# Expert kernel with attention: the end of phase one in an order of its own, and the expert rows weighed on VectorE

## Chip, core and metric

One core of a Trainium2 chip runs one program. The metric is its device time in microseconds (us), the median of the runs shown. The engines are TensorE (PE in the profile, its weight loads PEld), VectorE (DVE), ScalarE (ACT), GpSimd (POOL) and SyncE (SP), which issues plain DMAs.

## What is computed

```python
x = x + tanh(g_xattn) * attention(layernorm(x), ctx)        # 16 heads of 32, 128 keys
y = layernorm(x)
logits = y @ router_w.T + router_b                           # 16 experts, top 2
gates = softmax(top-2 logits)
slot = expert * 640 + place in token order                   # capacity 640 per expert
h = gelu(rows @ w1[e] + b1[e])                               # 512 -> 2048
expert_out = h @ w2[e] + b2[e]                               # 2048 -> 512
out = x + tanh(g_ffn) * sum over kept slots of gate * expert_out
```

There are 4096 tokens of 512 numbers, all in float32. A product is made of three TensorE products of high and low parts.

## The kernel before

**Phase one** handles 8 groups (g = 0 to 7) of 512 tokens, four tiles of 128 rows each. A step has eight slots; the table SLOTS says which product stands in which slot and how many steps it lags behind, and the table SIDE does the same for VectorE's small work. Scores and softmax of group g are in step g; the output products ("O", one per tile, 12 matmuls, function project) of group g in step g + 1; the choice of experts and the placing of group g (functions choose and place, in 3 and 5 parts) in steps g + 1 and g + 2. So behind the last scores there are steps 8 and 9, in which only the lagging work runs. All products but scores and turned probabilities pass through a ring of two PSUM banks (work_filled, work_drained): a product waits until ScalarE or VectorE has drained the one two before.

For each tile VectorE adds the attention output to the row (residual, L1287), takes statistics (L1203), means, the inverse root in a seed and three rounds (L1216 to L1229), and normalises (L1235) into xn2, which TensorE turns (L932) for the router. The tiles x2 (three) and xn2 (two) are buffers used in turn; SyncE stores them to HBM (out and xn_dram). place ends in dest and entry (L1375 to L1380): slot number, token and weight. GpSimd writes them to the slot table in eight indirect DMAs per group (scatter, L580), waits until they have landed (scattered) and then frees the buffers (entry_free, L602), for which VectorE waits in the fifth part of place. Scatters of group g stand in step g + 3, those of group 7 in step 10 on GpSimd alone. SyncE, behind its last store, loads the first eight weight matrices (L532, L533). GpSimd then reads the table (L620) and gathers five tiles of rows (L626), and TensorE turns them (L1021).

**Phase two** loops over 16 experts. TensorE multiplies up (L842 to L844) and down (L1067 to L1069) in pairs of hidden units, u = 0 to 15; ScalarE makes high parts and gelu, VectorE low parts (h_l, L1532; w_l, L1511 and L1517). At the end of an expert VectorE adds the bias b2 to five tiles of rows in PSUM (add_bias, L1551, into y_sb); GpSimd multiplies each by the weights of its slots (L646, into y_w) and adds it to out with an indirect DMA (L649); when all five have landed it frees y_sb. The arms ARMS choose how many rows an expert has, in steps of 64.

## Time and profile before

| what | us |
|---|---|
| median of 3 runs (1994.7 to 1996.33) | 1995.24 |
| the profiled execution's own time | 1995.34 |
| its span in the trace | 1993.4 |
| TensorE busy | 1849.2 (93%) |
| VectorE busy | 1225.7 (61%) |
| ScalarE busy | 1136.8 (57%) |
| GpSimd busy | 637.1 (32%) |

The share of an engine is an average over phases. Phase one and its end reach to 548.5 us, the experts to 1965.5 us; the stretches have to be read apart. A wait is put down to the instruction that released it.

### The profile page before, as it was taken

Reading aid. Unit: us, or ns where it says so; the run is one execution under the profiler, and the core shown is the slowest. Engines: PE = TensorE matmul, PEld = TensorE weight load, DVE = VectorE, ACT = ScalarE, POOL = GpSimd, SP = SyncE. Lnnn points to the kernel's source line nnn. Section 1 sums busy time; section 2 is a strip of 40 time slices with the busy share of each in tenths; the row PEclk is TensorE's granted clock in tenths of the full one; section 3 lists DMA queues with packets and bytes.
Section 4 is the critical chain, followed back from the end, with each engine's and each line's share of the span. In section 5 each row is a group of like instructions: output and inputs, shape, how many; then the busy total and the mean of one; then the engine's idle time right before and its main releaser. Section 6 shows DMA issues by size and latency. Waiting matters only on the chain.

```text
span 1993.4 us, 31254 instructions
## 1 busy us (share of the span) xinstructions
PE 1849.2 (93%) x9682; PEld 1558.9 (78%) x9683; DVE 1225.7 (61%) x3176; ACT 1136.8 (57%) x2438; POOL 637.1 (32%) x430
## 2 busy tenths in 40 slices
PE   6899999996299999999999999999999999999994
PEld 4677777774197889889988988888888888997893
DVE  6578888865366554674486357665646565449533
ACT  3777777773166544574475457665555555448442
POOL 0332555553413140333053122522315041205403
PEclk8999999998599999999999999999999999999997
DMA  6022221112434342354255326534435263426512
GB/s 227 22 85 85 74 84 49 62 64 80 143 117 131 138 108 98 102 183 121 89 150 145 112 78 195 163 97 152 130 119 155 89 163 95 113 82 200 142 47 26
DMA packets 83990, 225.06 MB, mean 113 GB/s; under 512 B 12577, under 2 KB 13217, under 8 KB 83954
## 3 DMA queue, kind: packets, MB, share of 16 engines
q1 hardware_dynamic: 63042, 181.18, 26.0%
q0 software_dynamic: 20912, 43.42, 11.3%
q8 instruction: 20, 0.33, 0.1%
q14 instruction: 16, 0.13, 0.0%
HBM read 184.04 MB, written 40.52 MB: 113 GB/s over the span
## 4 chain that ended last, share of the span: by engine, by line
PE 79%; DVE 9%; issue 5%; ACT 3%; POOL 2%; DMA 1%; DVEq 0%; POOLq 0%; SPq 0%; ACTq 0%
PE banks L842 14%; PE banks L844 13%; PE banks L843 13%; PE banks L1067 10%; PE banks L1068 10%; PE banks L1069 10%; ACT prob L685 2%; PE banks L1021 2%; PE banks L904 1%; PE banks L1052 1%; PE banks L1053 1%; PE banks L916 1%; DVE stats L1203 1%; DVE x L1287 1%; DMA slot_table<-entry,dest 1%
## 5 line engine op out<-in xcount | busy, mean ns | idle before, releaser
L1532 DVE TENSOR_TENSOR h_l<-h_f,h_h 128x768 fp32r<-128x768 f32 (+2 forms) x272 | 254.3, 938 | 552.7 <-ACT h_h L798 552.0
L797 ACT ACTIVATE h_f<-banks,b_cur 128x768 f32<-128x768 f32 (+2 forms) x272 | 235.5, 866 | 462.6 <-PE banks L844 462.2
L842 PE MATMUL banks<-xT_h,w_h 128*128 128x384 f32 (+4 forms) x1344 | 446.0, 332 | 9.5 <-issue 6.3
L844 PE MATMUL banks<-xT_h,w_l 128*128 128x384 f32 (+4 forms) x1344 | 443.6, 330 | 0.0
L843 PE MATMUL banks<-xT_l,w_h 128*128 128x384 f32 (+4 forms) x1344 | 443.0, 330 | 0.0
L646 POOL TENSOR_SCALAR y_w<-y_sb,tab_cur 128x512 f32<-128x512 f32 x80 | 182.2, 2277 | 809.1 <-DVE y_sb L1551 809.1
L1067 PE MATMUL banks<-w_h,h_h 128*128 128x512 f32 x896 | 354.5, 396 | 6.5 <-DVE h_l L1532 6.2
L1068 PE MATMUL banks<-w_l,h_h 128*128 128x512 f32 x896 | 350.8, 392 | 0.0
L1069 PE MATMUL banks<-w_h,h_l 128*128 128x512 f32 x896 | 349.6, 390 | 0.0
L842 PEld LDWEIGHTS banks<-xT_h,w_h 128*128 128x128 f32 x1344 | 254.3, 189 | 39.3 <-issue 12.1
L843 PEld LDWEIGHTS banks<-xT_l,w_h 128*128 128x128 f32 x1344 | 254.5, 189 | 16.5
L844 PEld LDWEIGHTS banks<-xT_h,w_l 128*128 128x128 f32 x1344 | 254.6, 189 | 10.4
L787 ACT ACTIVATE w_h<-raw_w 128x512 fp32r<-128x512 f32 x258 | 163.0, 632 | 131.1 <-PE banks L1069 95.7
L798 ACT ACTIVATE h_h<-banks,b_cur 128x768 fp32r<-128x768 f32 (+2 forms) x272 | 233.4, 858 | 0.0
L685 ACT ACTIVATE prob<-banks,nmax 128x128 f32<-128x128 f32 x512 | 180.3, 381 | 44.3 <-DVE nmax L1266 43.8
L586 POOL TENSOR_TENSOR prob<-prob,rinv 128x1024 f32<-128x1024 f32 x64 | 121.4, 1897 | 258.4 <-DVE rinv L1274 258.4
L1067 PEld LDWEIGHTS banks<-w_h,h_h 128*128 128x128 f32 x896 | 168.6, 188 | 38.3 <-DVE h_l L1532 7.8
L1069 PEld LDWEIGHTS banks<-w_h,h_l 128*128 128x128 f32 x896 | 168.3, 188 | 36.5
L1068 PEld LDWEIGHTS banks<-w_l,h_h 128*128 128x128 f32 x896 | 168.7, 188 | 27.6
L1517 DVE TENSOR_TENSOR w_l<-raw_w,w_h 128x512 fp32r<-128x512 f32 x258 | 176.6, 685 | 11.5 <-ACT w_h L787 11.1
L1511 DVE TENSOR_TENSOR w_l<-raw_w,w_h 128x512 fp32r<-128x512 f32 x258 | 176.2, 683 | 0.2 <-ACT w_h L775 0.2
L775 ACT ACTIVATE w_h<-raw_w 128x512 fp32r<-128x512 f32 x258 | 162.6, 630 | 11.3 <-DVEq L1505 11.3
(165 smaller groups left out, 2749.0 us busy)
## 6 DMA issues: line engine op xcount, KB each, us to landing
raw_w<-in_w SPq DMA_DIRECT2D x258, 512.0 KB, 4.1
out_rows<-x SPq DMA_DIRECT2D x37, 256.0 KB, 2.9
x_sb<-in_x SPq DMA_DIRECT2D x8, 1024.0 KB, 6.3
xr<-in_x SPq DMA_DIRECT2D x8, 1024.0 KB, 8.2
xn_rows<-xn SPq DMA_DIRECT2D x32, 256.0 KB, 2.1
b_sb<-in_b SPq DMA_DIRECT2D x16, 256.0 KB, 4.4
xg<-xn_rows,tab_next POOLq DMA_INDIRECT x85, 4.1
xn_rows<-x SPq DMA_DIRECT2D x5, 256.0 KB
```

The costliest lines, as they stand in the source:

```text
L646: pool.tensor_scalar(y_w[:, i, :], y_sb[:, i, :], tab_cur[:, i, 1:2].bitcast(F32), None, ALU.mult).then_inc(y_weighted, 1)
L685: ins = act.activation(prob[:, j % 2, h, :], psum[:, 2 * (j % 2) + bank, (h % HQ) * KEYS:(h % HQ + 1) * KEYS], ACT.Exp, bias=nmax[:, j % 2 ...
L797: act.activation(h_f[:, u % 2, cols], h_filling(u)[:, cols], ACT.Gelu, bias=bias)
L798: return act.activation(h_h[:, u % 2, cols], h_filling(u)[:, cols], ACT.Gelu, bias=bias)
L842: pe.matmul(dst, ah, bh, start=(i == 0), stop=False)
L843: pe.matmul(dst, ah, bl, start=False, stop=False)
L844: ins = pe.matmul(dst, al, bh, start=False, stop=(i == n - 1))
L1067: pe.matmul(y, hh, wh, start=first, stop=False, skip_group_check=not first)
L1068: pe.matmul(y, hh, wl, start=False, stop=False, skip_group_check=not first)
L1069: ins = pe.matmul(y, hl, wh, start=False, stop=True, skip_group_check=not first)
L1517: dve.tensor_tensor(w2_l[:, n], raw2[:, r, n * D:(n + 1) * D], f32(w2_h[:, n]), ALU.subtract).then_inc(w2_split, 1)
L1532: return dve.tensor_tensor(h_l[:, u % 2, cols], h_f[:, u % 2, cols], f32(h_h[:, u % 2, cols]), ALU.subtract)
```

## The change

Steps 8 and 9 are no longer run from the tables on TensorE, ScalarE and VectorE; their work is written out by itself. GpSimd keeps its steps 8 and 9, and scatters group 7 behind them.

- TensorE: all eight PSUM banks are used apart from each other. The output products of group 7 are made in two halves, heads of contexts 0 and 1 first (all four tiles), contexts 2 and 3 later, accumulated in banks 0 to 3.
- VectorE: the residual goes back into xr in place, the normalised rows into x_sb, four tiles at once; group 6 is placed (parts 3 to 5) behind the four normalised tiles. Group 7's entries have tiles of their own, last_dest and last_entry, with no wait for entry_free.
- SyncE stores those four tiles.
- Experts: VectorE multiplies the bias row by the slot weights (weigh_bias, five tiles, behind units 8 to 12) and at the end does the product with the weights and the sum in one instruction, into y_w; GpSimd only issues the DMAs. The bias row is loaded behind the first pair of weights.

```diff
+        PV_BANK = {1: 5, 2: 6, 3: 7}
+        BLOCK_BANK = {G - 2: 4, G - 1: 0}
...
 # SyncE
+            def store_last(g):
+                for t in range(TPG):
+                    sp.wait_ge(end_output_drained, t + 1)
+                    sp.dma_start(out[...], xr[:, t, :]).then_inc(x2_stored[min(t % 3, 1)], 16)
+                for t in range(TPG):
+                    sp.wait_ge(xn2_ready, g * TPG + t + 1)
+                    sp.dma_start(xn_dram[...], x_sb[:, t, :]).then_inc(xn2_stored[t % 2], 16)
...
-                    if pair == NRAW:
+                    if pair == 0:
                         sp.dma_start(b2_sb[:], b2[...].broadcast_to([P, D])).then_inc(b2_loaded, 16)
 # GpSimd
-            for g in range(LOOP[1], ITERATIONS + 1):
+            for g in range(LOOP[1], ITERATIONS):
                 step(g)
+            for t in range(TPG):
+                scatter(G - 1, t, last_dest, last_entry)
+            pool.wait_ge(scattered, G * (16 * 2 * TPG))
...
-                    wait_apart(pool, y_biased, e * ST + i + 1)
-                    pool.tensor_scalar(y_w[:, i, :], y_sb[:, i, :], tab_cur[:, i, 1:2].bitcast(F32), None,
-                                       ALU.mult).then_inc(y_weighted, 1)
                     wait_apart(pool, y_weighted, e * ST + i + 1)
 # TensorE
+            end_context(1)
+            turn_probs(G - 1, NHALF - 2)
+            end_rows(G - 2, 2)
+            pe.wait_ge(end_context_drained, 1)
+            end_rows(G - 2, 3)
+            end_output(0, 0)
+            end_output(1, 0)
+            end_blocks(G - 2)
+            pe.wait_ge(exp_done, NHALF * G)
+            end_output(2, 0)
+            end_logits(G - 2)
+            end_output(3, 0)
+            turn_probs(G - 1, NHALF - 1)
+            end_context(2)
+            end_context(3)
+            pe.wait_ge(end_logits_drained, 1)
+            end_counts(G - 2)
+            pe.wait_ge(end_context_drained, DC - 1)
+            for t in range(TPG):
+                end_output(t, 1)
+            for t in range(TPG):
+                if t == 1:
+                    pe.wait_ge(end_counts_drained, 1)
+                end_rows(G - 1, t)
+            pe.wait_ge(end_output_drained, TPG)
+            end_blocks(G - 1)
+            end_logits(G - 1)
+            end_counts(G - 1)
 # VectorE
+            def end_residual(t):
+                dve.wait_ge(end_output_filled, t + 1)
+                dve.scalar_tensor_tensor(out=xr[:, t, :], in0=psum[:, t, :], scalar=tgx[:, 0:1], in1=xr[:, t, :],
+                                         op0=ALU.mult, op1=ALU.add).then_inc(end_output_drained, 1)
+            end_context(1)
+            reciprocals(G - 1, NHALF - 1)
+            end_logits(G - 2)
+            end_context(2)
+            end_context(3)
+            end_counts(G - 2)
+            place(None, G - 2, 0)
+            place(None, G - 2, 1)
...
+            for t in range(TPG):
+                normalise(x_sb[:, t, :], xr[:, t, :], t, pair_mv).then_inc(xn2_ready, 1)
+            for part in range(2, 5):
+                place(None, G - 2, part)
+            end_logits(G - 1)
+            end_counts(G - 1)
+            for part in range(5):
+                place(None, G - 1, part, last_dest, last_entry)
...
-                dve.tensor_tensor(y_sb[:, i, :], psum[:, i, :], b2_sb[:], ALU.add).then_inc(y_biased, 1)
+                dve.scalar_tensor_tensor(out=y_w[:, i, :], in0=psum[:, i, :], scalar=tab_cur[:, i, 1:2].bitcast(F32),
+                                         in1=b2_w[:, i, :], op0=ALU.mult, op1=ALU.add).then_inc(y_weighted, 1)
...
+                    if 0 <= u - FU // 2 < ST:
+                        weigh_bias(e, u - FU // 2)
```

What it moves in the order of VectorE, at the last output products of group 7. Before, two tiles are normalised ahead of the last residual (line numbers are those of each kernel):

```order
L1227 TENSOR_TENSOR newton<-x_rstd 128x2
L1228 TENSOR_TENSOR newton<-newton,neg_half_var 128x2
L1229 SCALAR_TENSOR_TENSOR x_rstd<-newton,x_rstd 128x2
L1235 TENSOR_SCALAR xn<-x,x_mean_var,x_rstd 128x512 x2
L1287 SCALAR_TENSOR_TENSOR x<-banks,tanh_gx,xr 128x512
L1203 BN_STATS stats<-x 128x6
L1209 BN_AGGR x_mean_var<-stats 128x2 x2
L1216 TENSOR_SCALAR ve<-x_mean_var 128x2
```
After, from the end of the placing's second part on:

```order
L1667 SCALAR_TENSOR_TENSOR xr<-banks,tanh_gx,xr 128x512 x2
L1347 BN_STATS stats<-xr 128x6
L1667 SCALAR_TENSOR_TENSOR xr<-banks,tanh_gx,xr 128x512
L1347 BN_STATS stats<-xr 128x6
L1667 SCALAR_TENSOR_TENSOR xr<-banks,tanh_gx,xr 128x512
L1347 BN_STATS stats<-xr 128x6 x2
L1353 BN_AGGR x_mean_var<-stats 128x2 x4
L1360 TENSOR_SCALAR ve<-x_mean_var 128x4
L1361 TENSOR_SCALAR neg_half_var<-ve 128x4
L1362 TENSOR_SCALAR newton<-ve 128x4
L1364 TENSOR_SCALAR x_rstd<-newton 128x4
L1371 TENSOR_TENSOR newton<-x_rstd 128x4
```
The four residuals and statistics now stand together, and the means of all four tiles behind them.

TensorE, around the counts of group 6's chosen experts (L954, L955), which stand between the output products of tiles 1 and 2 of group 7, before:

```order
L842 MATMUL banks<-wo_h,oT_h 128x512
L843 MATMUL banks<-wo_l,oT_h 128x512
L844 MATMUL banks<-wo_h,oT_l 128x512
L954 MATMUL banks<-chosen,strict_upper 128x64
L955 MATMUL banks<-chosen,ones 128x64
L842 MATMUL banks<-wo_h,oT_h 128x512
L843 MATMUL banks<-wo_l,oT_h 128x512
L844 MATMUL banks<-wo_h,oT_l 128x512
```
After, around the same counts (L1125, L1126; the first row ends the first half of tile 3, L971 turns the last probabilities and L1087 are the last two contexts):

```order
L1096 MATMUL banks<-wo_l,oT_h 128x512
L1097 MATMUL banks<-wo_h,oT_l 128x512
L971 MATMUL banks<-ident,prob 128x128 x8
L1087 MATMUL banks<-probT,v_cur 32x512 x8
L1125 MATMUL banks<-chosen,strict_upper 128x64
L1126 MATMUL banks<-chosen,ones 128x64
L1095 MATMUL banks<-wo_h,oT_h 128x512
L1096 MATMUL banks<-wo_l,oT_h 128x512
L1097 MATMUL banks<-wo_h,oT_l 128x512
```
All first halves stand ahead of the last contexts and the counts, all second halves behind them; before, every output product stood behind the contexts.

GpSimd, in the loop over the experts, from the gathering of the next expert's rows to the first adding DMA, before:

```order
L641 REGISTER_ALU
L402 ISA
L626 DMA xg<-xn_rows,tab_next 128x512 x5
L402 ISA
L646 TENSOR_SCALAR y_w<-y_sb,tab_cur 128x512
L649 DMA out_rows<-y_w,tab_cur 4736x512
```
After:

```order
L679 REGISTER_ALU
L417 ISA
L664 DMA xg<-xn_rows,tab_next 128x512 x5
L417 ISA
L684 DMA out_rows<-y_w,tab_cur 4736x512
```
The product in front of the DMA is gone.

## Rows read from the trace of the kernel before

**Rows 1.** Busy time in stretches; columns: stretch, length, engines (instructions), PE clock, DMA share, GB/s.

```profile
456.50:548.50 92.00, 39.65 (x174) 25.77 (x173) 39.63 (x187) 17.91 (x43) 37.88 (x35) 0.63 0.31 101
548.50:1965.50 1417.00, 1395.85 (x7278) 1223.29 (x7278) 836.49 (x1979) 797.53 (x1184) 390.18 (x260) 1.00 0.42 124
1965.50:1993.40 27.90, 0.00 (x0) 0.00 (x0) 4.09 (x7) 0.51 (x1) 16.31 (x10) 0.56 0.38 47
```
**Rows 2.** Timeline of TensorE, end of phase one; start, duration, line, tiles, idle before and releaser.

```profile
461.11 1.12 PE L932 MATMUL banks<-ident,xn 128*128 128x128 f32 x4 [1.83 <-DVE xn L1235]
...
491.08 0.39 PE L843 MATMUL banks<-wo_l,oT_h 128*128 128x512 f32 x1
491.31 0.39 PE L844 MATMUL banks<-wo_h,oT_l 128*128 128x512 f32 x1
...
500.67 1.97 PE L932 MATMUL banks<-ident,xn 128*128 128x128 f32 x8 [5.38 <-DVE xn L1235]
503.42 1.94 PE L939 MATMUL banks<-x2T,rw_sb 128*32 128x512 f32 x8 [0.78 <-ACT x2T L712]
...
541.15 1.09 PE L1021 MATMUL banks<-ident,xg 128*128 128x128 f32 x4 [29.39 <-DMA xg<-xn_rows,tab_next]
```
**Rows 3.** Timeline of VectorE, end of phase one.

```profile
462.66 0.16 DVE L1380 TENSOR_SCALAR trash_f<-trash_f 128x8 f32<-128x8 f32 x1
...
490.53 0.16 DVE L1227 TENSOR_TENSOR newton<-x_rstd 128x2 f32<-128x2 f32 x1
...
492.40 1.00 DVE L1235 TENSOR_SCALAR xn<-x,x_mean_var,x_rstd 128x512 f32<-128x512 f32 x2
...
500.07 1.00 DVE L1235 TENSOR_SCALAR xn<-x,x_mean_var,x_rstd 128x512 f32<-128x512 f32 x2
...
514.00 0.17 DVE L1350 TENSOR_SCALAR kept<-pk 128x8 f32<-128x8 f32 x1
...
519.17 0.17 DVE L1375 CAST dest<-dest_f 128x8 int32<-128x8 f32 x1 [3.00 <-POOLq L602]
```
**Rows 4.** Timeline of GpSimd, end of phase one.

```profile
503.20 0.95 POOL L580 DMA_INDIRECT slot_table<-entry,dest  x1 [23.81 <-DVE trash_f L1380]
...
512.04 0.96 POOL L580 DMA_INDIRECT slot_table<-entry,dest  x1 [0.30 <-issue]
520.70 0.96 POOL L580 DMA_INDIRECT slot_table<-entry,dest  x1 [7.70 <-DVE trash_f L1380]
```
**Rows 5.** Timeline of GpSimd, then of VectorE, behind the last product.

```profile
1966.82 1.57 POOL L646 TENSOR_SCALAR y_w<-y_sb,tab_cur 128x512 f32<-128x512 f32 x1 [76.61 <-DVE y_sb L1551]
1969.26 1.86 POOL L649 DMA_INDIRECT out_rows<-y_w,tab_cur  x1 [0.86 <-DVE y_sb L1551]
...
1985.65 1.60 POOL L649 DMA_INDIRECT out_rows<-y_w,tab_cur  x1 [0.80 <-POOL y_w L646]
```
```profile
1965.92 3.07 DVE L1551 TENSOR_TENSOR y_sb<-banks,b_sb 128x512 f32<-128x512 f32 x5
```
**Rows 6.** Busy time in two short stretches, columns as in rows 1.

```profile
1987.00:1990.00 3.00, 0.00 (x0) 0.00 (x0) 0.00 (x0) 0.00 (x0) 0.25 (x1) 0.50 0.71 87
516.00:520.00 4.00, 0.00 (x0) 0.00 (x0) 0.93 (x10) 0.00 (x0) 0.00 (x0) 0.50 0.03 3
```
**Rows 7.** Groups by line, whole span; busy us, mean ns, idle before and releasers.

```profile
L1532 DVE TENSOR_TENSOR h_l<-h_f,h_h 128x768 fp32r<-128x768 f32 (+2 forms) x272 | 254.3, 938 | 552.7 <-ACT h_h L798 552.0
...
L646 POOL TENSOR_SCALAR y_w<-y_sb,tab_cur 128x512 f32<-128x512 f32 x80 | 182.2, 2277 | 809.1 <-DVE y_sb L1551 809.1
...
L1551 DVE TENSOR_TENSOR y_sb<-banks,b_sb 128x512 f32<-128x512 f32 x80 | 49.1, 680 | 0.0
...
L1287 DVE SCALAR_TENSOR_TENSOR x<-banks,tanh_gx,xr 128x512 f32<-128x512 f32 x32 | 23.9, 748 | 22.3 <-PE banks L844 22.2
...
L1235 DVE TENSOR_SCALAR xn<-x,x_mean_var,x_rstd 128x512 f32<-128x512 f32 x32 | 16.0, 542 | 2.0 <-DVE den L1365 1.3
```
**Rows 8.** Waits of TensorE in the experts, 560 to 1966 us; total, times, longest.

```profile
PE banks L1067 <- DVE h_l L1532: 6.2, 6, 2.1
```

More of the change, by code:

```diff
@@ L575, in add_bo, with scatter @@
                     .then_inc(xr_ready, 1)
-            def scatter(g, t):
+            def scatter(g, t, to=dest, what=entry):
                 wait_apart(pool, entry_ready, g + 1)
@@ new lines, in end_output @@
+            def end_output(t, part):
+                ts, dst = slice(t * P, (t + 1) * P), psum[:, t, :]
+                for c in (2 * part, 2 * part + 1):
+                    pe.matmul(dst, oT_h[:, c, ts], wo_h[:, c, :], start=(c == 0), stop=False)
+                    pe.matmul(dst, oT_h[:, c, ts], wo_l[:, c, :], start=False, stop=False)
+                    ins = pe.matmul(dst, oT_l[:, c, ts], wo_h[:, c, :], start=False, stop=(c == DC - 1))
+                if part == 1:
+                    ins.then_inc(end_output_filled, 1)
@@ new lines, in end_rows, with end_blocks @@
+            def end_rows(g, t):
+                rows = xn2[:, t % 2, :] if g == G - 2 else x_sb[:, t, :]
+                pe.wait_ge(xn2_ready, TPG * g + t + 1)
+                for c in range(DC):
+                    ins = pe.transpose(psum[:, X2T_BANK[g, t], c * P:(c + 1) * P], rows[:, c * P:(c + 1) * P], ident[:])
+                ins.then_inc(end_rows_filled, 1)
+            def end_blocks(g):
+                pe.wait_ge(end_rows_drained, X2T_COUNT[g, TPG - 1])
+                for c in range(DC):
+                    ins = pe.matmul(psum[c * DH:(c + 1) * DH, BLOCK_BANK[g], :], rw_sb[:, c, :], x2T[:, c, :],
+                                    start=True, stop=True)
+                ins.then_inc(end_blocks_filled, 1)
@@ new lines, in end_logits, with end_counts @@
+            def end_logits(g):
+                pe.wait_ge(end_blocks_drained, g - (G - 2) + 1)
+                for t in range(TPG):
+                    ins = pe.matmul(psum[:, LOGIT_BANK[g], t * E:(t + 1) * E], lgT[:, t * P:(t + 1) * P], sum_blocks[:],
+                                    start=True, stop=True)
+                ins.then_inc(end_logits_filled, 1)
+            def end_counts(g):
+                pe.wait_ge(chosen_ready, g + 1)
+                m, dst = chosen[:].rearrange("p t e -> p (t e)"), psum[:, COUNT_BANK[g], :]
+                pe.matmul(dst[:, 0:TPG * E], before[:], m, start=True, stop=True)
+                pe.matmul(dst[:, TPG * E:2 * TPG * E], ones[:], m, start=True, stop=True).then_inc(end_counts_filled, 1)
@@ L1491, in _ @@
             base += links_of(LOOP[0]) * (LOOP[1] - LOOP[0])
-            for g in range(LOOP[1], ITERATIONS):
+            for g in range(LOOP[1], G):
                 step(g, base)
@@ L1496, in _, with end_context, end_logits @@
             steps.enter(base)
+            def end_context(c):
+                dve.wait_ge(o_hi, DC * (G - 1) + c + 1)
+                dve.tensor_tensor(oT_l[:, c, :], psum[:, PV_BANK[c], :], f32(oT_h[:, c, :]), ALU.subtract)\
+                    .then_inc(end_context_drained, 1)
+            def end_logits(g):
+                n = g - (G - 2) + 1
+                dve.wait_ge(end_logits_filled, n)
+                dve.tensor_tensor(logits[:], psum[:, LOGIT_BANK[g], 0:TPG * E].rearrange("p (t e) -> p t e", t=TPG),
+                                  rb_sb[:, None, :].broadcast_to([P, TPG, E]), ALU.add).then_inc(end_logits_drained, 1)
+                wait_apart(dve, end_logits_drained, n)
+                for part in range(3):
+                    choose(None, part)
```

123 lines of the change are left out of this document (106 added, 17 removed).

## The prediction

> **What bounds the kernel now.** I read four views in this order: the busy time in four stretches of the span, the timelines of each engine through the end of phase one, the rows behind the last product, and the groups by line for the price of one instruction. The four stretches [rows 1] show where there is anything to win. From 548.5 to 1965.5 us TensorE is busy 1395.9 of 1417 us: the experts are bound by TensorE, and 21 us of idle is all that another engine's speed could give back there. Two stretches are different. From the last scores at 456.5 us to the first expert product at 548.5 us, 92 us pass of which TensorE works 39.7. And behind the last product, 27.9 us pass in which it does nothing.
>
> In the first of the two, the reader should follow three engines. TensorE [rows 2] stops for VectorE (5.38 us for the last normalised rows alone), its products are slow, as at the lower of its two clock levels (four transposes take 1.12 us), at 461 us and again from 500 us, and after 511 us it stands still for 29.39 us until gathered rows arrive. VectorE [rows 3] has worked out the entries of the last group, but for writing them, at 516.2 us, and then waits 3.00 us for GpSimd, since the buffers of group 6 are still read by its scatters. GpSimd [rows 4] is the engine that ends the stretch: eight scatters of group 6 from 503.20, the last issued at 512.04, then nothing until 520.70, then eight scatters of group 7, and behind them the slot table is read and rows are gathered. So what counts is when scatter number one of group 7 starts: 520.70 us.
>
> In the tail [rows 5] VectorE adds the biases from 1965.92, and GpSimd weighs a tile and issues its adding DMA by turns: the first DMA at 1969.26, the fifth at 1985.65, one per 4.10 us. The span ends 7.75 us after the fifth was issued.
>
> **The change, end of phase one.** I follow the new order on the old durations. Nothing changes up to the last scores at 456.5 us. VectorE ends the old step's entries at 462.7 [rows 3], then takes the low part of context 1 before the reciprocals (0.7 us, which delays GpSimd's last softmax product and the bias sum, and nobody waits for them). TensorE then has all first halves in a row: transposes, 24 products, block sums and logits. Products follow each other at 0.23 us at the higher clock [rows 2], nearly twice that at the lower. The clock was at the lower level at 461.11; where it rises again the old order cannot tell, and I let it be low for half of the 24: 24 products are 8 us, the transposes, sums, logits and the last turn of probabilities about 5, and the copy of those by ScalarE and two contexts 3. From 463.5 that gives 479.7. The last context's high and low part take 1.3, so the second halves run from 481.0, 24 products at 0.23, to 486.7; before, the last output product ended at 491.7.
>
> VectorE needs one residual (0.75 us [rows 7]) and one statistics instruction over as many elements per tile, which I put at 0.7; together that is about TensorE's 1.4 us per half tile, so the last statistics end 2.2 us behind TensorE, at 489.2. Means and seed of all four tiles together I estimate at 1.2 us by the pitch of the small steps (nine steps from 490.53 to 492.40 are 0.21 us each [rows 3]); the nine root steps are 1.9; the four normalised tiles follow at about 0.5 us each, at 492.8 to 494.2. The placing of group 6 comes only behind them: from 514.00 to 516.2 its last parts took 2.2 us, and the end 0.7 after the wait [rows 3], so 2.9 us: 497.2. Scatters of group 6 then start at about 498.0 instead of 503.20 [rows 4], and the last one is issued 8.8 us later, at 506.9.
>
> The new buffers take VectorE's wait away, but GpSimd's own is kept: it still waits for group 6 to land before it goes on. So the 8.66 us from the last issue (512.04) to 520.70 shrink only in part. Of it, 1.1 was the turn over VectorE (the wait [rows 3] ended at 519.17, GpSimd went on at 520.70, and some 0.5 of that it needs in any case). The landing itself took 7 us; from 516 us the DMA engines stood at 0.03 of their time [rows 6], so it is the end of the eight weight loads, 3 us before, that it follows. These loads are issued behind the last normalised row, which comes 6.9 us earlier (494.2 against 501.1 [rows 3]), so landing comes at about 511.7. VectorE's own chain for group 7 is the other bound: the first normalised rows at 492.8, four tiles of transposes at the lower clock to 497.0, one copy by ScalarE (0.7), and then what took from 503.42 [rows 2] to 516.2 us before (12.8: block sums, logits, chosen, counts, placing) and 0.7 for writing the entries: 511.2. Both arrive within half a microsecond. Scatter one of group 7 starts at **512.2**, which is **8.5 us** earlier. The bounds: if neither the weight loads nor the clock were in the way, 3 us better (11); if the landing keeps its 16 us behind the scatters' start and VectorE's end comes 3 us later, 5. Everything behind, with the first gather, moves along unchanged: that part of the code is the same.
>
> **The tail.** The multiplication of GpSimd goes: 80 times 2.28 us [rows 7], 1.57 where nothing runs beside it [rows 5]. VectorE does it in the same instruction that adds the bias, now the form of a residual, 0.75 instead of 0.68 us [rows 7]. The first weighed tile is there at 1966.7, and by the gap of 0.86 us that GpSimd shows ahead of its DMA, the first is issued at 1967.5 instead of 1969.26. How close the next ones follow, the old trace doesn't show. From below: 1.26 us, the pitch of the scatters to the table [rows 4]. From above: 4.1 as now. One issue alone takes 1.60 us [rows 5], with 0.3 between two 1.9. The DMA engines are busy 0.71 of the 3 us behind the fifth issue [rows 6], 2.1 us for one, so they can take one per 2.1 us. I take 2.1, the larger of these two: the fifth is issued at 1975.9 and the span ends 7.75 later, at 1983.7. **9.7 us** less; with 1.26 us it is 13.1, with 4.1 only 1.7.
>
> **Inside the experts.** VectorE gets five products of a bias row with the weights in the middle of each expert (0.54 us each by the nearest row, a normalised tile [rows 7]), and the reader sees what hides them: ahead of the 272 subtractions of the hidden units it is idle 552.7 us, 2.0 each, for ScalarE. At the start of an expert it is tight: there TensorE waited 6.2 us in six places for the first of them [rows 8], behind the five bias sums. These are 0.07 slower each, 0.35 per expert, so five or six such starts cost 1.7 us. Against it stands that GpSimd no longer reads there. I take **+0.5 us**; bounds -3 and +4. The earlier load of the bias row is issued some 40 us ahead of its use and costs nothing; if it were late, its landing of a few us would show as a wait of VectorE.
>
> **Sum.** The profiled execution took 1995.34 us: 1995.34 - 8.5 - 9.7 + 0.5 = **1977.6 us**. The median of the three runs is 0.1 lower.
>
> **The rivals.**
> First, the end of phase one gives only 3 to 4 us. The landing of group 6 is still in GpSimd's queue, and if it follows the scatters' last issue by the same 7 us and they start at 501 because VectorE now puts four tiles' roots and rows in front of all placing, group 7 starts at 516 to 517 and the time is 1982. For it: the wait is kept. Against: the roots are no longer for four tiles than for two.
> Second, the adding DMAs don't overlap: each is issued only when the one before has landed or nearly so, 3.7 us, and the tail gives 3.5: 1984. For it: no two of them ran together before. Against: 0.71 of the time busy for 3 us is all they take.
> Third, relief: the waits for VectorE's first subtraction (6.2 us [rows 8]) came from GpSimd's products of 2.28 us and go with them, and my 0.5 with them: 1977.6 - 0.5 - 6.2 = 1970.9. Against: one subtraction takes 0.94 us over all [rows 7], though GpSimd multiplies beside only a few of them, and what stands ahead of the first one is VectorE's own five bias sums. The Trainium skill, SBUF — State Buffer, section Who interferes with whom, says that a VectorE instruction with two SBUF inputs and a GpSimd instruction that reads SBUF lock each other out for their whole length; by that rule this rival is what the change brings.
> Fourth, on the slow side: VectorE becomes the bound in the experts. One mechanism: the five products fall behind the weight split and ahead of the next subtraction, and if its idle time of 2 us isn't there when they run, 5 x 0.54 + 0.35 = 3 us pass to TensorE in each of 16 experts, 49 us: 2026.6. It decides from 1.1 us per expert on (17.7 / 16). Against: 2.0 us of idle ahead of every subtraction.
> That the change does not do what it says: GpSimd's kept wait leaves group 7 at 520.7 and the fourth mechanism takes 0.6 us per expert, which eats the tail's 9.7; the time stays within 4 us of now.
>
> **How the numbers follow.** Forecast 0.60 (1974 to 1981), first rival 0.15, second 0.10, third 0.08, fourth 0.04, that nothing is left of it 0.03. The range from 1971 to 1984 leaves out the third, the fourth, the last and half of the second: 0.2. A difference of 0.2%, 4 us, is about what a measurement here can tell from none. Faster than 1991.2: all but the last two, 0.93; within: 0.03; slower: 0.04.
>
> **What would show it.** In the new trace: scatters of group 6 from about 498 and of group 7 from about 512, with GpSimd idle between for a DMA or for VectorE's last entries; no wait of VectorE between the last two groups; first expert product at 540. In the tail: no GpSimd compute, adding DMAs 2 us apart, the end 16 to 18 us behind the last product. In the experts: TensorE's waits for the first subtraction 0.3 longer or gone. I am wrong if the weight loads hold the scatters longer than they did, if adding DMAs wait for each other, or if VectorE's waits for ScalarE in mid-expert fall to zero.

## The result, and the profile after

| | before | changed kernel |
|---|---|---|
| median (4 runs each) | 1994.97 us | 1970.61 us (1969.56 to 1970.92) |
| span of the profiled execution | 1993.4 us | 1968.8 us |

The ratio is 0.9879, with a 95% interval of 0.9867 to 0.9891. The direction was forecast; the time is 7.0 us below the forecast of 1977.6 and 0.4 us below its range. The busy time in three stretches of the new trace, with the columns of [rows 1]:

```profile
456.50:537.80 81.30, 36.03 (x174) 24.53 (x173) 37.43 (x174) 17.91 (x43) 38.52 (x35) 0.67 0.37 118
537.80:1950.10 1412.30, 1393.61 (x7278) 1224.87 (x7278) 838.56 (x2059) 797.43 (x1184) 243.41 (x185) 1.00 0.41 124
1950.10:1968.80 18.70, 0.00 (x0) 0.00 (x0) 4.48 (x7) 0.60 (x1) 8.18 (x5) 0.56 0.56 70
```

Taken to the hundredth from the timelines, the spans divide like this:

| part | before | after | difference | forecast |
|---|---|---|---|---|
| to the first expert product | 548.49 | 537.78 | -10.7 | -8.5 |
| experts, to the end of the last product | 1416.86 | 1412.25 | -4.6 | +0.5 |
| behind it | 28.05 | 18.77 | -9.3 | -9.7 |

**End of phase one.** The timeline of TensorE, then of VectorE, then of GpSimd, as in [rows 2 to 4]:

```profile
461.24 0.66 PE L1105 MATMUL banks<-ident,xn 128*128 128x128 f32 x4 [1.64 <-DVE xn L1379]
...
484.18 0.39 PE L1097 MATMUL banks<-wo_h,oT_l 128*128 128x512 f32 x1
...
537.78 0.68 PE L909 MATMUL banks<-xT_h,w_h 128*128 128x384 f32 x1 [0.92 <-DVE xT_l L1723]
```
```profile
489.56 1.91 DVE L1379 TENSOR_SCALAR x_sb<-xr,x_mean_var,x_rstd 128x512 f32<-128x512 f32 x4
...
507.44 0.17 DVE L1524 CAST last_dest<-dest_f 128x8 int32<-128x8 f32 x1
...
508.00 0.17 DVE L1529 TENSOR_SCALAR trash_f<-trash_f 128x8 f32<-128x8 f32 x1
```
```profile
495.12 0.96 POOL L615 DMA_INDIRECT slot_table<-entry,dest  x1 [14.84 <-DVE trash_f L1529]
...
511.40 1.06 POOL L615 DMA_INDIRECT slot_table<-last_entry,last_dest  x1 [6.38 <-DMA slot_table<-entry,dest]
...
523.61 0.91 POOL L658 DMA_DIRECT2D tab_next<-slot_table  x1 [2.23 <-DMA slot_table<-last_entry,last_dest]
526.96 1.02 POOL L664 DMA_INDIRECT xg<-xn_rows,tab_next  x1 [2.44 <-DMA tab_next<-slot_table]
```

Four transposes take 0.66 us at 461.24 where they took 1.12 before [rows 2]: the granted clock from 461 to 462 us was 1.00 here and 0.50 there. The second halves end at 484.6, before the end of the output products at 491.7. VectorE's wait for the buffers of group 6 is gone: it writes last_dest straight behind its chain. GpSimd's own wait for group 6 to land is what is late now, 3.4 us behind VectorE's entries (508.00 to 511.40). In all kernels here that don't have this wait, GpSimd starts 0.97 or 0.98 us behind the entries; so it holds group 7's first scatter back by 2.4 us. What that is worth is tried below.

**Tail.** GpSimd, to be read against [rows 5], and one stretch with the columns of [rows 1]:

```profile
1952.21 1.63 POOL L684 DMA_INDIRECT out_rows<-y_w,tab_cur  x1 [84.28 <-DVE y_w L1758]
1954.15 1.89 POOL L684 DMA_INDIRECT out_rows<-y_w,tab_cur  x1 [0.30 <-DVE y_w L1758]
1956.34 1.55 POOL L684 DMA_INDIRECT out_rows<-y_w,tab_cur  x1 [0.30 <-issue]
1958.20 1.55 POOL L684 DMA_INDIRECT out_rows<-y_w,tab_cur  x1 [0.31 <-issue]
1960.06 1.55 POOL L684 DMA_INDIRECT out_rows<-y_w,tab_cur  x1 [0.30 <-issue]
```
```profile
1955.00:1965.00 10.00, 0.00 (x0) 0.00 (x0) 0.00 (x0) 0.00 (x0) 5.69 (x4) 0.50 0.96 125
```

Five adding DMAs follow each other at 1.96 us on average. That is GpSimd's own time for issuing them: each takes 1.55 to 1.89 us with 0.3 between two, so the last three are 1.86 apart. From 1955 to 1965 us the DMA engines are busy 0.96 of the time. The whole tail has 0.56 of 18.7 us of their work (the third of the three stretches above), 2.1 us for each of five additions, which is more than 1.86: the additions queue, and the end comes 8.7 us behind the fifth issue and not 7.75.

**Experts.** To see where the 4.6 us are, I cut the stretch at the first subtraction of each expert's turned rows (xT_l), and number the pieces by expert. Ten of them differ by 0.23 us at most. These do more:

| expert | 2 | 3 | 5 | 7 | 8 | 9 |
|---|---|---|---|---|---|---|
| before | 114.68 | 65.82 | 65.40 | 65.31 | 82.75 | 83.03 |
| after | 112.95 | 65.08 | 64.65 | 64.63 | 82.35 | 82.60 |

Experts 3, 5, 7, 8 and 9 take 362.31 us before and 359.31 after, 3.0 less. Expert 2 has another 1.7. The beginning of expert 5 shows the first kind. Before, VectorE and GpSimd, then TensorE:

```profile
1008.18 0.93 DVE L1542 CAST half_rows_high_low<-h_h 128x128 fp32r<-128x128 f32 x1
...
1009.23 0.73 DVE L1546 CAST half_rows_high_low<-h_h 128x64 fp32r<-128x64 f32 x1
```
```profile
1008.35 2.30 POOL L646 TENSOR_SCALAR y_w<-y_sb,tab_cur 128x512 f32<-128x512 f32 x1
```
```profile
1007.99 0.49 PE L1067 MATMUL banks<-w_h,h_h 128*128 128x512 f32 x1 [1.40 <-DVE h_l L1532]
...
1010.03 0.50 PE L1052 MATMUL banks<-w_h,half_rows_high_low 128*128 128x512 f32 x1 [0.39 <-DVE half_rows_high_low L1547]
...
1010.87 0.42 PE L842 MATMUL banks<-xT_h,w_h 128*128 128x320 f32 x1
```

and after, VectorE, then TensorE:

```profile
995.57 0.22 DVE L1742 CAST half_rows_high_low<-h_h 128x128 fp32r<-128x128 f32 x1
...
995.91 0.21 DVE L1746 CAST half_rows_high_low<-h_h 128x64 fp32r<-128x64 f32 x1
```
```profile
995.38 0.49 PE L1211 MATMUL banks<-w_h,h_h 128*128 128x512 f32 x1 [1.70 <-DVE h_l L1732]
...
997.33 0.31 PE L909 MATMUL banks<-xT_h,w_h 128*128 128x320 f32 x1
```

The copies of the half tile took 0.93 and 0.73 us beside GpSimd's product and take 0.22 and 0.21 now. The wait for the first subtraction became 0.3 us longer, as forecast (1.40 to 1.70), but behind it the wait of 0.39 for the half rows is gone: from TensorE's first product with the hidden rows to its next products with turned rows (L842, L909) it is 1.95 us now and was 2.88. So 0.93 less stands against 0.3 more, which is most of the 0.75 us of this expert. Experts 3 and 7 show the same. In experts 8 and 9 something else was slow before as well: the first two subtractions took 1.96 us together, half of it beside GpSimd's product. VectorE and GpSimd at the start of expert 8 before, then VectorE there after:

```profile
1250.13 1.96 DVE L1532 TENSOR_TENSOR h_l<-h_f,h_h 128x512 fp32r<-128x512 f32 x2
```
```profile
1251.13 2.44 POOL L646 TENSOR_SCALAR y_w<-y_sb,tab_cur 128x512 f32<-128x512 f32 x1
```
```profile
1235.98 1.02 DVE L1732 TENSOR_TENSOR h_l<-h_f,h_h 128x512 fp32r<-128x512 f32 x2
```

The waits of TensorE in the experts, as in [rows 8]; before, the two that fell, and then after:

```profile
PE banks L1052 <- DVE half_rows_high_low L1547: 2.0, 6, 0.4
PE banks L842 <- DVE w_l L1511: 1.4, 2, 1.1
```
```profile
PE banks L1211 <- DVE h_l L1732: 6.9, 4, 2.4
...
PE banks L1196 <- DVE half_rows_high_low L1747: 0.9, 3, 0.3
```

The three waits for half rows that are gone are those of experts 3, 5 and 7. The two for the weight subtraction (L1511) both stood in expert 14, where the wait for the first subtraction grew from 2.05 to 2.36 us, and that expert is 0.2 us shorter.

### The profile page after: what moved, and what is told of

Same layout as the page of the kernel before. It is cut to its first block, busy times and chain, and to the rows that moved or that the text cites. A ratio compares the mean times of both kernels' runs of the same rounds, so it can differ in the third digit from the quotient of the medians.

```text
span 1968.8 us, 31175 instructions
## 1 busy us (share of the span) xinstructions
PE 1843.2 (94%) x9682; PEld 1559.5 (79%) x9683; DVE 1226.2 (62%) x3243; ACT 1136.7 (58%) x2438; POOL 483.0 (25%) x350
## 4 chain that ended last, share of the span: by engine, by line
PE 81%; DVE 9%; issue 4%; ACT 3%; POOL 1%; DMA 1%; DVEq 0%; SPq 0%; POOLq 0%; ACTq 0%
PE banks L909 14%; PE banks L911 14%; PE banks L910 14%; PE banks L1211 10%; PE banks L1212 10%; PE banks L1213 10%; ACT prob L720 2%; PE banks L1165 2%; PE banks L971 1%; PE banks L1197 1%; PE banks L1196 1%; PE banks L983 1%; DVE stats L1347 1%; DVE nmax L1410 1%; POOL slot_table L615 1%
## 5 line engine op out<-in xcount | busy, mean ns | idle before, releaser
L1732 DVE TENSOR_TENSOR h_l<-h_f,h_h 128x768 fp32r<-128x768 f32 (+2 forms) x272 | 247.2, 911 | 548.8 <-ACT h_h L865 548.0
L909 PE MATMUL banks<-xT_h,w_h 128*128 128x384 f32 (+4 forms) x1344 | 445.0, 331 | 7.7 <-issue 6.3
L684 POOL DMA_INDIRECT out_rows<-y_w,tab_cur x80 | 144.1, 1802 | 979.7 <-DVE y_w L1758 965.1
L909 PEld LDWEIGHTS banks<-xT_h,w_h 128*128 128x128 f32 x1344 | 254.4, 189 | 34.3 <-DVE xT_l L1723 8.0
L842 ACT ACTIVATE w_h<-raw_w 128x512 fp32r<-128x512 f32 x258 | 162.6, 630 | 8.4 <-DVEq L1705 8.4
```

The costliest lines, as they stand in the source:

```text
L909: pe.matmul(dst, ah, bh, start=(i == 0), stop=False)
L1732: return dve.tensor_tensor(h_l[:, u % 2, cols], h_f[:, u % 2, cols], f32(h_h[:, u % 2, cols]), ALU.subtract)
```

## The experiments

The runs of before beside the four sets were at 1995.91, 1994.25, 1993.14 and 1994.06 us. In the texts on record and below, "before" and "after" are the two kernels.

**One part alone.** First the new end of phase one with the old experts, then the new experts with the old end.

```diff
+ end of phase one as in the changed kernel
- weigh_bias, weigh_rows on VectorE
+ add_bias on VectorE, product on GpSimd
```

> The kernel before with the end of phase one alone written out by itself (own banks, halves, rows in place, own last entries); the experts stay as before, GpSimd multiplies by the weights. Theory (the parts add up): the first expert product comes at about 537.8 us as with the whole change, 10.7 us ahead of before, experts and tail as before: 1984.5 us. Rival (part of the experts' gain comes from the end of phase one, by the clock or by the state of the DMA queues at their start): the experts get shorter here as well, by 1.5 to 4.6 us: 1980 to 1983.

> The kernel before with the experts' part alone: VectorE weighs the bias rows in mid-expert and the rows at the end, GpSimd only issues DMAs; the end of phase one as before. Theory: first expert product at 548.5 us as before, experts 3 to 5 us shorter, tail 9.3 us shorter: 1981 to 1983 us. VectorE's copies for the half tiles (0.93 us in the worst places before, 0.22 usual) are never slow. Rival (the experts' gain is not theirs, only the tail's is): 1986 us, experts within 0.5 us of before.

Measured: 1984.49 us (ratio 0.9944, 0.9927 to 0.996) for the end alone, and 1980.68 (0.9919, 0.9902 to 0.9935) for the experts alone. The gains of 11.4 and 15.2 against 1995.91 add up to 26.6, and together they had 24.4; single executions of the kernel with the experts alone differ by 5.6 us, so the parts add up as well as can be told. By their traces: with the end alone the first expert product stands at 537.64 and the tail is 27.99 us; with the experts alone they are 548.48 and 18.53. Experts 3, 5, 7, 8 and 9 together take 363.0 us in the first and 359.3 in the second. So the 3.0 us belong to the experts' part. But expert 2 takes 113.34 with the end alone and 114.54 with the experts alone: that 1.7 does not come from the experts' part.

**Is it GpSimd's product?** The changed kernel, with the product put back on GpSimd, where it reads y_w and writes a tile that nobody reads.

```diff
                     wait_apart(pool, y_weighted, e * ST + i + 1)
+                    pool.tensor_scalar(idle_w[:], y_w[:, i, :], tab_cur[...], None, ALU.mult)
                     pool.indirect_dma_start(...)
```

> The changed kernel with one thing added: ahead of each adding DMA GpSimd multiplies the finished tile by its weights once more, into a tile that nobody reads, and waits for it. So VectorE's work is the new one and GpSimd reads SBUF in the rhythm of before; the result is the same. Theory (the experts got shorter because GpSimd no longer reads while VectorE copies and subtracts): copies and subtractions of VectorE are slow again under it (some 60 of them, 30 us of VectorE's time in all), the experts take 3 to 4 us more than in the changed kernel, the tail 7 to 9 us more: 1981 to 1984 us. TensorE's wait for the first subtraction stays 0.3 us longer than before in the narrow experts. Rival (the gain is from VectorE's new instructions or from earlier gathers): experts within 1 us of the changed kernel, only the tail longer: 1978 to 1980 us.

Measured: 1987.01 us (0.995, 0.9933 to 0.9966), more than either theory gave. The tail is back at 28.08 us, 9.3 more; experts 3, 5, 7, 8 and 9 take 362.9 us; expert 2 takes 114.61. The wait of TensorE for the half rows is that of before again, and of the wait for the weight subtraction a third has come back. VectorE's copies of 128x128 in the experts (columns as in [rows 7]) are as slow as before, where their mean over the whole span is 250 ns:

```profile
PE banks L1200 <- DVE half_rows_high_low L1751: 2.0, 6, 0.4
PE banks L913 <- DVE w_l L1715: 0.5, 1, 0.5
```
```profile
L1746 DVE CAST half_rows_high_low<-h_h 128x128 fp32r<-128x128 f32 x251 | 64.3, 256 | 0.0
```

The same group in the changed kernel:

```profile
L1742 DVE CAST half_rows_high_low<-h_h 128x128 fp32r<-128x128 f32 x251 | 55.9, 223 | 0.0
```

A product on GpSimd that does nothing for the result brings the 3.6 us in these five experts and the tail's 9.3 back. That is the cause of both.

**Reading or any access?** The same place, but GpSimd only writes.

```diff
-                    pool.tensor_scalar(idle_w[:], y_w[:, i, :], tab_cur[...], None, ALU.mult)
+                    pool.memset(idle_w[:], 0.0)
```

> After, with a GpSimd instruction ahead of each adding DMA that only writes 128x512 zeros to a tile nobody reads (where the kernel with a weighing product there showed CAST of 128x128 at 256 ns and the 128x64 difference at 253 ns against 223 and 219, and 3.0 us more in experts 3, 5, 7, 8 and 9 together). Theory: it is GpSimd's reading of SBUF beside its writing that shuts VectorE out; a pure write leaves the means at 223 and 219 and the experts at 1412 to 1414, and only the tail grows by the write's own length. Rival: any long SBUF access of GpSimd does it, and the means rise in proportion to its length: some 240 ns for a write half as long as the product, experts about 1.5 us longer.

Measured: 1973.89 us (0.9898, 0.9882 to 0.9915). GpSimd's write and VectorE's copy:

```profile
L686 POOL MEMSET idle_w<- 128x512 f32 x80 | 79.9, 999 | 903.0 <-DVE y_w L1762 903.0
```
```profile
L1746 DVE CAST half_rows_high_low<-h_h 128x128 fp32r<-128x128 f32 x252 | 62.4, 247 | 0.0
```

Both theories miss a part. The copy slows down to 247 ns beside a pure write, so for copies it isn't GpSimd's reading alone that shuts VectorE out, and the rival holds. But for the subtractions the theory holds. VectorE and GpSimd at the start of expert 5:

```profile
994.48 1.02 DVE L1736 TENSOR_TENSOR h_l<-h_f,h_h 128x512 fp32r<-128x512 f32 x2
```
```profile
993.93 1.12 POOL L686 MEMSET idle_w<- 128x512 f32 x1
```

The write lies beside the first two subtractions for 0.57 us here, and so it does in experts 3, 7, 8 and 9, and they take 1.02 us, as with nothing beside them; beside the product they took 1.96 before in experts 8 and 9. In time the write costs nothing: experts 3, 5, 7, 8 and 9 take 359.3 us, as without it, and the expert stretch 1411.8. The copies that it slows come later: counted from the expert's first turned rows, the first of them stands at 11.6 us or more in these five experts, where TensorE shows no wait for it, and with the product it stood at 8.6 to 10.2 us. The tail grew by 3.5 us; the issues are 2.9 us apart there, and the end comes 7.6 behind the fifth, so at that pitch the additions no longer queue.

**The term of 0.35 us per start.** The changed kernel without the product with the row's weight.

```diff
-                dve.scalar_tensor_tensor(out=y_w[:, i, :], in0=psum[:, i, :], scalar=tab_cur[...],
-                                         in1=b2_w[:, i, :], op0=ALU.mult, op1=ALU.add)
+                dve.tensor_tensor(y_w[:, i, :], psum[:, i, :], b2_w[:, i, :], ALU.add)
```

> After, with VectorE's end of an expert (weigh_rows) as a plain sum of product and weighed bias: the product with the row's weight is left out. It asks what the longer form of that instruction (743 ns against 680 ns for the plain sum of before) costs. My prediction gave it 0.35 us per expert where the next expert's start is tight. By it, experts 3, 5 and 7 go from 64.6-65.1 to about 64.3 us, experts 8 and 9 from 82.4 and 82.6 to about 82.1 and 82.3, the tail is 0.1 us shorter, and the time is 1969, between 1968.5 and 1969.5. Rival: the four rows ahead of the first subtraction are not what the next start waits for any more; then the intervals stay within 0.1 us and the time is 1970.2.

Measured: experts 3, 5 and 7 take 64.77, 64.33 and 64.33 us (0.3 less each), 8 and 9 take 82.24 and 82.47 (0.11 and 0.13 less), 1.2 us in the five. The theory holds. (The kernel leaves the product out, so it adds rows without their weights.) The time, 1969.70 us (0.9875, 0.9855 to 0.9895), tells no difference, its single runs lying between 1965.69 and 1972.94; in the profiled execution the first expert product came late, at 539.89 us, and expert 2 took 115.0.

**What holds group 6's landing?** First the wait for it taken away ahead of group 7's scatters, which have tiles and slots of their own.

```diff
-                    if j == 6 and w.has(3):
+                    if j == 6 and w.has(3) and not (isinstance(g, int) and g == ITERATIONS - 1):
```

> The changed kernel without GpSimd's wait for the landing of group 6 (the step behind it and the count for VectorE go with it; nobody needs either, since group 7 has entries of its own). Theory: GpSimd goes from the last scatter of group 6 (issued at 504) to group 7 as soon as VectorE's entries are there (508.2), first scatter at 509.0 instead of 511.4; everything behind comes 2.4 us earlier: 1968.2 us. Rival (the DMA queues are what holds it: the weight loads delay the scatters' descriptors, or the second landing is slow instead): group 7's scatters start earlier, but the slot table is read at the same time as now, 523.6 us: 1970.6 us.

Measured: 1970.66 us (0.9873, 0.9856 to 0.9889), the same as with the wait. Group 7's scatters start 4.6 us earlier (2.2 of it because VectorE's entries came earlier, at 505.84 instead of 508.00, with the clock at 0.67 instead of 0.50 from 490 to 500 us), and their end is held instead:

```profile
506.81 0.97 POOL L615 DMA_INDIRECT slot_table<-last_entry,last_dest  x1 [2.24 <-DVE trash_f L1529]
...
521.96 0.91 POOL L658 DMA_DIRECT2D tab_next<-slot_table  x1 [5.28 <-DMA slot_table<-last_entry,last_dest]
```

So the table is read 1.65 us earlier (521.96 for 523.61), of the 4.6 that the scatters gained. The first expert product stands at 536.10, 1.7 us earlier, and expert 2 gives that back with 115.66 us. Then the last four of the eight first weight loads are held on SyncE, until the scatters of groups 6 and 7 have landed: with the landing wait, and without it.

```diff
             for pair in range(NRAW):
+                if pair == 2:
+                    sp.wait_ge(scattered, G * (16 * 2 * TPG))
                 load_weights(0, pair, None)
```

> After, with one wait more on SyncE: of the eight first weight loads (512 KB each) only four are issued at the end of phase one; the other four wait until every scatter of groups 6 and 7 has landed. It asks what holds the scatters of group 6 for 7.0 us behind their last issue (504.05 to 511.1 in the changed kernel; 2.2 us for group 7's). Theory: the weight transfers do. Then they land at about 507.2, the entries of group 7 (there at 508.2) set the next step, the first scatter of group 7 starts at about 508.5 instead of 511.40, the first expert product stands at about 534.9 instead of 537.78, and the time is 1967.7. Rival: the eight entries' own transfers need that long while nothing else runs; then nothing moves, 1970.6, or the four later loads, now beside the gathers, cost up to 2 us: 1972.6.

> The same, and GpSimd does not wait for the scatters of group 6 to land before it scatters group 7. With that wait gone and all eight loads in front, the first expert product moved from 537.78 to 536.10 only, since the table read then waited 5.3 us for the last landing. Theory (weight transfers hold the landings): the first scatter of group 7 at about 507, the landing 2.3 us behind the last issue, the first expert product at about 533.3, 1966.1. Rival (the entries' own transfers are what takes the time): as with the landing wait alone gone, 536.1 and 1968.9 by the profile.

Measured: 1972.69 us (0.9889, 0.9872 to 0.9905) with the wait, 1967.73 (0.9873, 0.9853 to 0.9893) without. GpSimd in the second, and then SyncE:

```profile
518.15 0.91 POOL L660 DMA_DIRECT2D tab_next<-slot_table  x1 [1.82 <-DMA slot_table<-last_entry,last_dest]
525.19 1.01 POOL L666 DMA_INDIRECT xg<-xn_rows,tab_next  x1 [6.12 <-DMA tab_next<-slot_table]
```
```profile
517.49 0.33 SPq L566 DMA_DIRECT2D raw_w<-in_w  x1
```

Behind the last scatter GpSimd waits 1.82 us instead of 5.28: weight loads do hold small transfers. But now they hold the next small one, the read of a 5 KB table, for 6.12 us instead of 2.44. Neither theory had that, and it ate the gain: the first product stood at 535.97, where all eight loads in front had left it at 536.10. That the profiled execution took only 1965.74 us comes from experts 0 and 1 (72.63 and 85.33 us; 75.27 and 87.07 in the changed kernel), where the granted clock was 1.00 from 535 to 550 and from 610 to 640 us, against 0.75 and 0.94. The kernel's four runs lie between 1965.48 and 1972.03. With the landing wait the table read was released after 6.11 us too, and the first product stood at 539.95, later than in the changed kernel and 5 us behind the 534.9 of the theory. The first scatter of group 7 stood at 510.08 there, not at 508.5: its DMA wait fell from 6.38 to 4.96 us. So the weight loads are at most a part of what makes group 6 land late, and some 3 us of it (4.96 against the 1.83 that GpSimd waits behind group 7) stay unexplained: from 500 to 510 us the DMA engines were busy only 0.03 of the time in that execution. That wasn't tried further.

**A version that beats the changed kernel.** No landing wait, and the four loads held until the five gathers have landed.

```diff
+                if pair == 2:
+                    for i in range(ST):
+                        sp.wait_ge(gathered[i], 16)
```

> After without the wait for group 6's scatters ahead of group 7's, and with the last four of the eight first weight loads held until the five gathers of expert 0 have landed (in the kernel that held them only until the scatters had landed, they were issued at 517.5, beside the table read at 518.15, and the gathers started 6.1 us behind that read instead of 2.4). Theory: what holds small transfers at this place is whatever weight load lies in the queues beside them. Then the table read starts at 518.2 again, the gathers at 521.5, the first expert product stands at about 532.3 (5.5 us earlier than in the changed kernel), and the time is about 1965, between 1963 and 1967, as TensorE's stretches at 1.2 GHz fall. Rival: the wait behind the table read is not the loads' doing; then the first product stays at 536 and the time at 1967.7. A second rival: pairs 2 and 3 now come too late for ScalarE's and VectorE's splitting, and expert 0 takes more than 77 us.

Measured: 1965.54 us (0.9862, 0.9845 to 0.9878). The chain is free of loads:

```profile
506.12 0.97 POOL L618 DMA_INDIRECT slot_table<-last_entry,last_dest  x1 [2.37 <-DVE trash_f L1532]
...
517.82 0.91 POOL L661 DMA_DIRECT2D tab_next<-slot_table  x1 [1.83 <-DMA slot_table<-last_entry,last_dest]
521.24 1.01 POOL L667 DMA_INDIRECT xg<-xn_rows,tab_next  x1 [2.51 <-DMA tab_next<-slot_table]
```

The first expert product stands at 531.95, and expert 0 takes 75.50 us, so pairs 2 and 3 come in time. Beside the two kernels without the landing wait above, at the same granted clock from 490 to 500 us (0.67 in all three), the first product is 4.0 and 4.2 us earlier.

**Again, and side by side.** What repeats in the changed kernel, and what does the better version gain beside it?

> The changed kernel itself, for a second trace. Theory: the differences of -0.7, -0.7, -0.7, -0.4 and -0.4 us in experts 3, 5, 7, 8 and 9 come back to 0.1 us, since they come from the work; the -1.7 us in expert 2 does not have to, since it is the stretch in which TensorE ran at 1.2 GHz behind a 3 us gap (112.95 here against 114.7 to 115.7 in three other traces). Rival: all of them come back, and expert 2 is a gain of the change too. Time 1970.6 by both.

> The kernel without the landing wait and with the last four first weight loads behind the gathers, run again, beside the changed kernel on the same chip. Theory: it is 4.5 us faster than the changed kernel (first expert product at 532 instead of 537.8 us, the experts within 1.5 us of each other), and its first product stands at 532 again. Rival: the 1965.5 of the first time was partly the chip (before was 1993.1 beside it, against 1994.3 to 1995.9 in the other comparisons), and 3.5 us are left.

> The changed kernel itself, as the partner of that comparison: 1970 (1969 to 1971). Its experts 3, 5, 7, 8 and 9 take 65.1, 64.65, 64.63, 82.35 and 82.6 us again, and expert 2 takes 112.9, if where TensorE's clock falls goes with the kernel; 114.5 or more, if it is chance from chip to chip.

Measured: the changed kernel 1969.84 us (0.9876, 0.986 to 0.9893) and 1971.21 (0.9878, 0.9861 to 0.9896); the version with the loads behind the gathers, beside the latter, 1967.30 (0.9858, 0.984 to 0.9877), 3.9 us less, between the theory's 4.5 and the rival's 3.5. All its eight runs (1965.08 to 1968.92) lie below all twelve of the changed kernel (1969.23 to 1972.64).

In three traces of the changed kernel, experts 3, 5, 7, 8 and 9 take 359.3, 359.3 and 359.2 us. Expert 2 takes 112.95, 112.94 and then 115.00, in the same program. There is a gap of some 3 us there (2.85, 2.87, 3.36) in which TensorE waits for nothing that the profile shows. Six microseconds behind it, in the second and in the third trace, with the columns of [rows 1]:

```profile
701.10:707.10 6.00, 6.00 (x37) 5.68 (x38) 2.23 (x5) 2.19 (x5) 5.09 (x4) 1.00 0.77 134
```
```profile
703.00:709.00 6.00, 6.00 (x31) 5.94 (x30) 0.48 (x1) 1.78 (x4) 5.08 (x4) 0.72 0.95 216
```

The granted clock is 1.00 in one and 0.72 in the other. Behind that gap TensorE sometimes runs a few microseconds at 1.2 GHz and sometimes doesn't, and this costs up to 2 us. The trace of before has the low one too, behind its gap of 3.06 us, and there expert 2 took 114.68:

```profile
711.85:717.85 6.00, 6.00 (x29) 6.00 (x30) 0.88 (x2) 0.65 (x2) 4.61 (x4) 0.72 0.62 190
```

After the second trace it looked like something of the kernel's; the third settled it as chance.

The same kind of chance showed in the better version. Its second execution had the first expert product at 534.96, not 531.95. The clock in 490 to 500 us was 0.50 there and 0.67 in the first, the eight block sums took 1.94 us against 1.07, and the first scatter of group 7 came at 509.17 against 506.12. Beside an execution of the changed kernel with the same clock (0.50 there), the better order gains 2.8 to 3.2 us to the first product, not the 5.5 that I expected.

## Why the prediction was right or wrong

**The tail, -9.7: nearly right in its size.** -9.3. The 2.1 us that one addition takes in the DMA engines is what the five cost, as forecast, but it does not set the pitch of the issues. GpSimd issues as fast as it can (1.96 on average, 1.86 at the end, near the 1.9 that I had passed over), which puts the fifth issue 0.5 earlier than forecast, and since the additions then queue, the end comes 1.0 later behind it (8.74). The two nearly cancel. The second rival, that the additions don't overlap, is excluded.

**End of phase one, -8.5: right in its chain, a term too small by 2.2.** Group 6 was to scatter at 498.0 and did at 495.12. Of these 2.9 us, 2.1 had come by the second halves, which ended at 484.6 instead of 486.7: the stretch of first halves and transposes was shorter than I had put it together, with the clock low for 8 of the 24 first products where I had let it be half. Little of this was of use. The landing came at about 511, as forecast (511.7), although the scatters started 2.9 us earlier, and group 7 started at 511.40 instead of 512.2. That was luck: I had hung the landing on the weight loads, 6.9 us earlier than before, but SyncE issued the first of them at 491.98 instead of 501.50, 9.5 us earlier, which by the same reasoning gives 509.1. The two later experiments on the weight loads show that this reason holds in part at most. The other 1.4 us come from further on, where I had written that everything moves along unchanged: GpSimd waited 2.23 us for group 7's scatters instead of 3.81. Its rows before, with the load that SyncE issued next, and then that load after:

```profile
529.53 0.96 POOL L580 DMA_INDIRECT slot_table<-entry,dest  x1 [0.30 <-issue]
534.31 0.93 POOL L620 DMA_DIRECT2D tab_next<-slot_table  x1 [3.81 <-DMA slot_table<-entry,dest]
```
```profile
524.79 0.34 SPq L532 DMA_DIRECT2D raw_w<-in_w  x1
```
```profile
513.06 0.34 SPq L566 DMA_DIRECT2D raw_w<-in_w  x1
```

The next load came 4.7 us ahead of the last scatter before, and 7.4 us ahead of it after (513.06 to 520.42), so less of it may have lain beside the last scatters. That this is the cause isn't shown: with that load issued within 0.15 us of the same time, the wait was 2.44 and 3.19 us in the other two traces of the changed kernel and 1.88 with the end of phase one alone. With no load beside them it is 1.83 us. The first rival, 3 to 4 us only, is excluded by the end of phase one alone (11.4).

**Inside the experts, +0.5: this step failed.** It was made of +1.7 for slower starts and -1.2 for relief, with a bound of -3. The first term is there: +1.2 in the five experts (three starts by 0.3, two by 0.1), and expert 14's wait grew by 0.3 too. The relief was mis-sized: in these five experts the net was -3.0, so relief was -4.2 where the sum has -1.2. I had argued against it that GpSimd multiplies beside only a few of VectorE's subtractions. But the few are those at an expert's start, where TensorE has little in hand: the first copies of the half tile took 0.93 and 0.73 us instead of 0.2, and in experts 8 and 9 the first two subtractions 1.96 instead of 1.02. Another 1.7 us in expert 2 lies within what the same program shows from one execution to the next (112.94 to 115.00), with the low clock in the trace of before; it belongs to no step.

**The third rival** said that relief takes the 6.2 us of waits for the first subtraction away, and gave 1970.9, which is nearly the time measured. It is right in its mechanism and wrong in its place: these waits are 6.9 us now. What fell are the waits for the half rows (2.0 to 0.9) and, in expert 14, for the weight subtraction (1.4 to 0). Its number came out by luck, by the sum of other differences. The Trainium skill, SBUF — State Buffer, section Who interferes with whom, says that a VectorE instruction with two SBUF inputs contends with a GpSimd instruction that reads SBUF and not with one that only writes it. These traces agree: the first two subtractions took 1.96 us beside the product and 1.02 beside the write. The same section of the Trainium skill says that casts can enter modes with two ports, in which they contend with GpSimd. The copies here are casts, and they were slowed by the product (0.93 us at worst, a mean of 256 ns) and by the write (247) against 223; in which mode they ran no trace shows.

**The fourth rival** and "nothing left" are excluded: in experts 4 and 6, which take 113.2 us both before and after, five bias products of 0.48 us each hide completely, and the longer DVE instruction costs nothing there either.

In sum, the forecast had 2.2 too little at the end of phase one, 5.1 in the experts (3.5 of work, 1.7 of chance, 0.1 the other way), 0.4 too much in the tail. 1977.6 - 2.2 - 5.1 + 0.4 = 1970.7.

## What to carry to other kernels

Before work is taken off a lightly loaded engine, look for what runs beside it at the tight places, not at averages: one row of 0.93 us among many of 0.22 was the hint, and it stood in the trace of before. Small transfers on a critical chain (a scatter of entries, a 5 KB table) should have no bulk loads beside them; hold the bulk back until the whole chain has passed, since holding it for half the chain only moves the collision. And when two traces of a kernel agree on 1.7 us, that is not yet proof that the kernel makes it.

## What the runs showed of the hardware that I had not expected

- Beside bulk loads of 512 KB, the read of a 5 KB table released GpSimd after 6.1 us in two executions, and without them after 2.4 to 2.5. Behind the last scatter the wait was 1.82 or 1.83 us in four executions without loads beside it, and up to 5.28 with them.
- A write of 128x512 by GpSimd takes 1.0 us, a product of the same size 2.2, and VectorE's 128x128 copy has a mean of 247 and 256 ns in the kernels with them, against 223. Two subtractions of SBUF tiles took 1.02 us beside the write, as with nothing beside them, and 1.96 beside the product.
- Where TensorE's clock rises again differs from one execution of the same program to the next. At two places of this kernel that is worth about 2 and 3 us.
